# A recommender kernel: the first attention layer's products of 128 by 128 written as four of 64 by 64

## What was changed

The history term and the product term each become four products with 64 rows and 64 columns of weights. Even columns (partitions 0 to 63 of the input) are summed in `p_h0`, odd ones (64 to 127) in a second bank, and the first and the second half of the moving columns go to the lower and the upper 64 output partitions. The item term is issued once for each bank with half of the columns. ReLU runs once for each bank, and the second layer's two products each wait for one of them. The second bank is the one that held the exponentials and a copied rank; both now live in SBUF.

```diff
+        rank_now = sb("rank_now", [P, TILES])
...
+        e_now = sb("e_now", [P, E_COLS])
...
-        p_score, p_e = bank("p_score"), bank("p_e")
+        p_score, p_h0_odd = bank("p_score"), bank("p_h0_odd")
+        p_h0_of = [p_h0[:, 0:NH], p_h0_odd[:, 0:NH]]
...
-                nc.scalar.activation(p_e[:, 0:E_COLS], unit_scores[:, s, :], ACT.Exp,
+                nc.scalar.activation(e_now[:, 0:E_COLS], unit_scores[:, s, :], ACT.Exp,
...
-                nc.scalar.activation(h0[:, s, :], p_h0[:, :], ACT.Relu, bias=b0[:, :]).then_inc(relu0_done[s], 1)
+                for c, done in enumerate((relu0_half[s], relu0_done[s])):
+                    nc.scalar.activation(h0[:, s, c * NH:(c + 1) * NH], p_h0_of[c], ACT.Relu, bias=b0[:, :]).then_inc(done, 1)
...
-                pe.wait_ge(relu0_done[s], g if s == 1 else g + 1)
-                for q in range(2):
-                    last = nc.tensor.matmul(p_h1[q * 2 * A1:(q + 1) * 2 * A1, 0:NH], w1[:, :], h0[:, s, q * NH:(q + 1) * NH],
+                for c, done in enumerate((relu0_half[s], relu0_done[s])):
+                    pe.wait_ge(done, g if s == 1 else g + 1)
+                    last = nc.tensor.matmul(p_h1[c * 2 * A1:(c + 1) * 2 * A1, 0:NH], w1[:, :], h0[:, s, c * NH:(c + 1) * NH],
...
-                nc.tensor.matmul(p_h0[:, :].rearrange("p (k b) -> p k b", k=HALF), w_item[:, :],
-                                 itemT[0:D, bass.ds(t * P, P)].unsqueeze(1).broadcast_to([D, HALF, P]),
-                                 start=True, stop=False)
+                for c in range(2):
+                    nc.tensor.matmul(p_h0_of[c].rearrange("p (k b) -> p k b", k=2), w_item[:, :],
+                                     itemT[0:D, bass.ds(t * P, P)].unsqueeze(1).broadcast_to([D, 2, P]),
+                                     start=True, stop=False)
...
-                nc.tensor.matmul(p_h0[:, :], w_hist[:, :], histT[:, s, :], start=False, stop=False)
+                pe.sem_inc(pe_passed, 1)
+                for q in range(2):
+                    for c in range(2):
+                        nc.tensor.matmul(p_h0_of[c][q * A0:(q + 1) * A0, :], w_hist[c * D:(c + 1) * D, c * A0:(c + 1) * A0],
+                                         histT[c * D:(c + 1) * D, s, q * NH:(q + 1) * NH], start=False, stop=False)
                 pe.wait_ge(product_ready[s], g + 1)
-                nc.tensor.matmul(p_h0[:, :], w_product[:, :], productT[:, s, :],
-                                 start=False, stop=True).then_inc(layer0_done[s], 1)
-
+                pe.sem_inc(pe_passed, 1)
+                for q in range(2):
+                    for c in range(2):
+                        last = nc.tensor.matmul(p_h0_of[c][q * A0:(q + 1) * A0, :], w_product[c * D:(c + 1) * D, c * A0:(c + 1) * A0],
+                                                productT[c * D:(c + 1) * D, s, q * NH:(q + 1) * NH], start=False, stop=True)
+                last.then_inc(layer0_done[s], 1)
...
-                nc.vector.tensor_copy(p_rank.unsqueeze(1), rank_in[:, slot, :]).then_inc(rank_passed, 1)
+                nc.vector.tensor_copy(rank_now[:, :].unsqueeze(1), rank_in[:, slot, :]).then_inc(rank_passed, 1)
...
-                nc.vector.tensor_tensor(weighted[:, 0:D, 0:UNIT].rearrange("p d c -> p c d"), rows, p_e[:, 0:UNIT].unsqueeze(2).broadcast_to([P, UNIT, D]),
+                nc.vector.tensor_tensor(weighted[:, 0:D, 0:UNIT].rearrange("p d c -> p c d"), rows, e_now[:, 0:UNIT].unsqueeze(2).broadcast_to([P, UNIT, D]),
```

More of the change, by code:

```diff
@@ L247, in build_recommender @@
         p_features = p_score[:, SLOTS * UNIT:SLOTS * UNIT + F_DIM + HISTORY]
-        p_rank = p_e[:, N - TILES:N]
         p_order = [p_h0, p_h1]
-        p_records = [p_features[:, F_DIM:], p_e[:, 0:HISTORY]]
+        p_records = [p_features[:, F_DIM:], p_h0_odd[:, 0:HISTORY]]
         p_items = [p_T, p_h0]
@@ L319, in build_recommender @@
         layer0_done = slot_sems("layer0_done")
+        relu0_half = slot_sems("relu0_half")
         relu0_done = slot_sems("relu0_done")
@@ L586, in _ @@
                 act.dma_start(ids[:, n, :], per_row(table_ids)).then_inc(ids_loaded, 16)
-            for counted in (*copied, *relu0_done, *relu1_done, *scored, z_ready):
+            for counted in (*copied, *relu0_half, *relu0_done, *relu1_done, *scored, z_ready):
                 act.sem_inc(counted, 1)
@@ L843, in layer2 @@
                 for k in range(HALF // 2):
-                    last = nc.tensor.matmul(p_score[:, s * UNIT:(s + 1) * UNIT].rearrange("p (q k h) -> p k q h", q=2, k=2)[:, k, :, :],
+                    last = nc.tensor.matmul(p_score[:, s * UNIT:(s + 1) * UNIT].rearrange("p (q k c) -> p k c q", q=2, k=2)[:, k, :, :],
                                             h1[:, s, k * P:(k + 1) * P], w2[:, :], start=True, stop=True)
@@ L1203, in mark_rows @@
                 nc.vector.tensor_tensor(row_one_hot[:, 0, :, :], across[:, :].unsqueeze(1).broadcast_to(place_by_row),
-                                        p_rank.unsqueeze(2).broadcast_to(place_by_row), ALU.is_equal).then_inc(row_marked, 1)
+                                        rank_now[:, :].unsqueeze(2).broadcast_to(place_by_row), ALU.is_equal).then_inc(row_marked, 1)
             found = top[:, :, :].rearrange("p s c -> p (s c)")
@@ L1341, in flash @@
                 dve.sem_inc(dve_passed, 1)
-                nc.vector.tensor_copy(weighted[:, D:, 0:UNIT], p_e[:, 0:UNIT].unsqueeze(1))
-                nc.vector.tensor_tensor(weighted[:, :, UNIT], pooled[:, :], p_e[:, UNIT:E_COLS].broadcast_to([P, D + 1]), ALU.mult)
-                nc.vector.tensor_tensor(weighted[:, 0:D, 0:UNIT].rearrange("p d c -> p c d"), rows, p_e[:, 0:UNIT].unsqueeze(2).broadcast_to([P, UNIT, D]),
+                nc.vector.tensor_copy(weighted[:, D:, 0:UNIT], e_now[:, 0:UNIT].unsqueeze(1))
+                nc.vector.tensor_tensor(weighted[:, :, UNIT], pooled[:, :], e_now[:, UNIT:E_COLS].broadcast_to([P, D + 1]), ALU.mult)
+                nc.vector.tensor_tensor(weighted[:, 0:D, 0:UNIT].rearrange("p d c -> p c d"), rows, e_now[:, 0:UNIT].unsqueeze(2).broadcast_to([P, UNIT, D]),
                                         ALU.mult).then_inc(flash_step, 1)
```

## The computation

```
hist = hist_W[history_seq]                      # 1024 x 200 x 64
t = i_emb[:, None, :]
feat = concatenate([hist, tb, hist * t, hist - t], axis=-1)
h = relu(feat @ aW0 + ab0)                      # 256 -> 64
h = relu(h @ aW1 + ab1)                         # 64 -> 32
scores = (h @ aW2 + ab2)[..., 0]                # masked where history_seq == 0
w = softmax(scores, axis=-1)
pooled = einsum('bl,bld->bd', w, hist)
x = concatenate([u_emb, i_emb, c_emb, d_emb, user_dense, item_dense, pooled], axis=-1)
h = relu(x @ mW0 + mb0)                         # 244 -> 256
h = relu(h @ mW1 + mb1)                         # 256 -> 128
return sigmoid((h @ mW2 + mb2)[..., 0])
```

## The kernel as it stood

| | |
|---|---|
| time, median of 3 runs (lowest to highest) | 544.91 us (543.89 to 546.49) |
| the profiled execution's own time | 543.27 us |
| its span in the profile | 541.5 us |
| TensorE busy | 429.8 us, 79% |
| GpSimd busy | 390.1 us, 72% |
| VectorE busy | 309.1 us, 57% |
| ScalarE busy | 160.4 us, 30% |
| mean granted TensorE clock | 0.84 of full |

### Profiler output for the unedited kernel

How to read it: one execution, slowest core, us unless ns; L and a number is a source line. 1 busy time by engine, 2 the same in 40 slices (tenths; PEclk the granted TensorE clock), 3 DMA queues, 4 the chain that set the end, 5 groups by cost and what they waited for, 6 DMA issues and landing times.

```text
span 541.5 us, 8031 instructions
## 1 busy us (share of the span) xinstructions
PE 429.8 (79%) x1589; PEld 227.6 (42%) x1590; DVE 309.1 (57%) x1027; ACT 160.4 (30%) x421; POOL 390.1 (72%) x427
## 2 busy tenths in 40 slices
PE   1547889898889788888599799699886888759985
PEld 1527544444445344344244354335442334324444
DVE  8662367665775577656646567354753664333443
ACT  5111133432333142432224223222331224122241
POOL 7777777777777777777777777777777777777710
PEclk9956897998898999998969988957897669685595
DMA  6931111111111111111111111111111111111100
GB/s 86 60 36 29 28 31 28 28 26 27 27 27 27 28 26 27 27 28 27 26 25 28 28 27 27 28 26 27 27 28 27 27 25 28 27 28 27 27 9 1
DMA packets 20628, 15.52 MB, mean 29 GB/s; under 512 B 13389, under 2 KB 13889, under 8 KB 20577
## 3 DMA queue, kind: packets, MB, share of 16 engines
q0 software_dynamic: 13120, 13.46, 15.9%
q1 hardware_dynamic: 7025, 1.59, 1.6%
q10 hardware_dynamic: 432, 0.01, 0.0%
HBM read 15.00 MB, written 0.00 MB: 28 GB/s over the span
## 4 chain that ended last, share of the span: by engine, by line
POOL 49%; issue 23%; PE 16%; DVE 5%; DMA 3%; ACT 3%; POOLq 1%; DVEq 1%; ACTq 0%; SPq 0%
POOL hist L526 49%; PE p_h L863 2%; PE p_h L870 2%; PE p_score L881 1%; DMA features<-in_L_rec_item_W,ids_clamped 1%; PE p_misc L901 1%; PE p_h L872 1%; PE p_h L835 1%; PE p_score L844 1%; ACT wins L603 1%; DMA history<-in_r_history_seq 1%; PE p_score L787 1%; PE p_T L856 1%; DVE top L1215 1%; DVE unsorted L1220 1%
## 5 line engine op out<-in xcount | busy, mean ns | idle before, releaser
L526 POOL DMA_INDIRECT hist<-in_L_rec_hist_W,index_head x393 | 371.3, 945 | 120.9 <-issue 118.2
L1370 DVE TENSOR_TENSOR productT<-p_T,itemT 128x512 f32<-128x512 f32 x56 | 38.7, 692 | 105.9 <-ACT histT L646 66.7
L872 PE MATMUL p_h<-productT,w_product 128*128 128x512 f32 x112 | 72.2, 733 | 10.8 <-DVE productT L1370 10.8
L870 PE MATMUL p_h<-histT,w_hist 128*128 128x512 f32 x112 | 76.9, 774 | 0.0
L863 PE MATMUL p_h<-itemT,w_item 64*128 x112 | 73.8, 743 | 0.0
L856 PE MATMUL p_T<-identity,hist 128*128 128x128 f32 x224 | 38.0, 297 | 37.9 <-DMA hist<-in_L_rec_hist_W,index_head 28.5
L1344 DVE TENSOR_TENSOR weighted<-hist,p_e 128x512 f32<-128x512 f32 x57 | 60.9, 1068 | 0.0
L844 PEld LDWEIGHTS p_score<-w,h 128*128 128x128 f32 x228 | 35.2, 221 | 56.3 <-issue 40.9
L835 PE MATMUL p_h<-h,w 128*64 128x256 f32 x228 | 41.2, 441 | 21.7 <-ACT h L651 21.7
L640 ACT ACTIVATE p_e<-unit_scores,neg_max 128x9 f32<-128x9 f32 x57 | 15.5, 271 | 135.9 <-DVE neg_max L1336 135.9
L856 PEld LDWEIGHTS p_T<-identity,hist 128*128 128x128 f32 x224 | 28.1, 151 | 57.6 <-issue 43.7
(11 more groups left out here) (180 smaller groups left out, 439.8 us busy)
## 6 DMA issues: line engine op xcount, KB each, us to landing
hist<-in_L_rec_hist_W,index_head POOLq DMA_INDIRECT x393, 2.4
history<-in_r_history_seq SPq DMA_DIRECT2D x1, 800.0 KB, 5.0
features<-in_L_rec_user_W,ids_clamped POOLq DMA_INDIRECT x8
features<-in_L_rec_item_W,ids_clamped POOLq DMA_INDIRECT x8
mw<-in_L_rec_mW SPq DMA_DIRECT2D x1, 128.0 KB
extra_index<-index_head SPq DMA_DIRECT2D x8, 0.1 KB
hist<-extra_rows SPq DMA_DIRECT2D x8, 4.0 KB
features<-in_r_user_dense SPq DMA_DIRECT2D x1, 100.0 KB
```

The costliest lines, as they stand in the source:

```text
L526: pool.indirect_dma_start(hist[:, unit, k, :], None, hist_W, bass.IndirectOffsetOnAxis(ap=index[:, k:k + 1], axis=0),).then_inc(semaphore, 16)
L870: nc.tensor.matmul(p_h0[:, :], w_hist[:, :], histT[:, s, :], start=False, stop=False)
L872: nc.tensor.matmul(p_h0[:, :], w_product[:, :], productT[:, s, :], start=False, stop=True).then_inc(layer0_done[s], 1)
L1370: nc.vector.tensor_tensor(productT[:, s, :].rearrange("p (k b) -> p k b", k=HALF), p_T[:, :].rearrange("p (k b) -> p k b", k=HALF), itemT[ ...
```

## Timing with the edit

Slower: a run takes 3.6% more time than it did.

The changed kernel takes 564.49 us (median of 4 runs, 561.05 to 565.19) against 544.42 us for the kernel before (median of 4, 543.89 to 546.49). The ratio is 1.0361, with a 95% interval of 1.034 to 1.0383: slower by 20 us. This ratio and those further down are estimated with their intervals from the single runs, so they differ a little from the quotient of two medians. The profiled execution of the changed kernel took 565.19 us, its span is 563.4 us; before, the span was 541.5 us.

What follows compares the result with a forecast made beforehand. GpSimd's gather preparation was taken to pace the kernel, TensorE only the end. Tail savings of 1.0 + 0.85 + 0.15 = 2.0 us took 544.9 to 542.9 us, put at 542.6 for less half clock; range 540.2 to 544.9 us.

Steps and rivals of the forecast that it cites:

- one line of the sum: Exponentials and rank, moved to SBUF: they keep their sizes, counted as nothing in the forecast's sum.
- the weaker of its two ways to the other side: Gathers on GpSimd: multiplies with two SBUF inputs hold them up; no size given, slower in all 0.07.
- GpSimd paces the kernel: Most of the span: GpSimd prepares 393 row gathers, one every 1.25 us, and waits for almost nothing.
- the loss of some 50 us of TensorE's busy time: TensorE over most of the span: shorter products cut some 50 us of busy time, only lengthening its waits.
- the quadrants share the array: History and product terms: if quadrants overlap, each falls to about 0.65 us, from 1.10 and 1.02 us.
- The other way named for a slow result: TensorE: four products don't share the array, terms take about 2 us each, about 600 us; slower in all 0.07.
- the 2 us of the tail: Tail on TensorE: 1.0 + 0.85 + 0.15 = 2.0 us saved, from 544.9 to 542.9 us.
- the two terms of the last unit: Last unit's history and product terms: about 0.65 us each, 0.45 + 0.4 us saved.
- TensorE catching up before it: Before the last unit: TensorE is about 1 us late, and three shorter units catch up that 1 us.
- the split ReLU: Last unit: one more fixed part on ScalarE, but half the second layer starts early; 0.15 us saved.

## Review

### Why the prediction was wrong

The forecast was 542.6 us, a gain of about 2 us; measured were 564.5 us.

**The step that failed was one line of the sum: that the exponentials and the rank keep their sizes and lie in SBUF, which costs nothing.** VectorE's multiply of history rows by exponentials (1.07 us, 57 times) and its compare with the rank (1.22 us, six times in the loop) had one SBUF and one PSUM input; the change gives them two SBUF inputs. The instructions are not longer, but a gather whose preparation begins on GpSimd well before such an instruction is over ends only 0.69 us (multiply) or 0.82 us (compare) after it, and takes up to 1.74 us and, with the rank alone moved, up to 1.99 us instead of 0.94. **The main cause of the 20 us is that these held gathers make the 393 gathers 17.9 us longer** (mean 990 ns against 945), on an engine that waits for others for only 3 us between them, so all of it reaches the end: the last gather begins 19.2 us later.

Four kernels show it. With only the exponentials moved to SBUF the kernel took 558.6 us, 2.1% longer than before (1.4 to 2.7%), and with only the rank moved 549.1 us, 0.9% longer (0.5 to 1.2%). With both moved and TensorE's products left alone it took 3.09% longer (2.57 to 3.61%), the changed kernel beside it 3.23% (2.74 to 3.73%); its granted clock was 0.79 to 0.81 and the changed kernel's 0.71 to 0.73, so the lower clock is not what costs the 3%. With all of the new products but both buffers in PSUM the kernel took 549.4 us, 0.7% longer than before (0.4 to 1.0%), the mean gather was 945 ns again and the last one began at 517.5 us instead of 535.5.

The Trainium skill, "SBUF — State Buffer", section "Who interferes with whom", says that a VectorE instruction with two SBUF inputs contends with a GpSimd instruction that reads SBUF, and that the order of issue decides which of the two is held off. For the gathers the traces agree: one that began 0.04 us before the multiply kept its 0.94 us, one that began 0.04 us after its start took 1.73 us. That the multiply is held off when the gather comes first no run shows; it took 1.08 us in both cases. That section also says that a `tensor_tensor` was not seen to stall DMAs in a probe, and infers that the preparation of descriptors needs the write side; for these indirect gathers the measurement says otherwise (15.2 us under this `tensor_tensor`), and it decides.

The prediction did name this mechanism, as the weaker of its two ways to the other side, and gave it no price. An estimate of the price was possible: 57 multiplies of 1.07 us against a gather every 1.25 us, and about 1.07 − 0.25 us of their length in which a gather may begin and be held. That gives a chance of 0.8/1.25 and a mean hold of 0.4 us, so an estimate of 57 x 0.65 x 0.4 = 15 us; 15.2 us were found, in 33 held gathers. The 0.25 us is known only from the trace of the changed kernel; with the whole 1.07 us for it the estimate is 26 us, a clear loss as well.

**What held: GpSimd paces the kernel.** The expectation that shorter products bring nothing before the last gather is borne out by the kernel with the new products and PSUM operands, whose gathers run from 26.0 to 517.5 us, against 25.2 to 516.3 us before. What did not come is the loss of some 50 us of TensorE's busy time that was expected beside it: 431.9 us there and 438.6 us in the changed kernel, against 429.8 us, at a granted clock of 0.74 and 0.73 against 0.84.

**What held: the quadrants share the array.** A term was forecast at about 0.65 us and takes 0.67 and 0.62 us at full clock. The other way named for a slow result, four products one after the other and 600 us, did not come about. This is the same sharing that two products on 64 columns each showed before (0.65 us for four records of 256 columns). The Trainium skill, "TensorE: Matmul & The Clock Gate", section "Measured speedup vs the span model", lists such gains for tiles of 32 rows and columns, up to 10.6 times for sixteen of them, and counts about 4 ns of issue for each tile. Here four tiles of 64 by 64 start within 20 ns of each other and gain 1.6 to 1.7 times.

**What missed by its size: the 2 us of the tail.** The forecast took 0.85 us of them from the two terms of the last unit, 1.0 us from TensorE catching up before it and 0.15 us from the split ReLU. They were worked out from an execution whose last unit ran at full clock. The chain of waits of the changed kernel at its last unit (start us, us, what):

```profile
544.84 0.62 PE p_h L878
...
545.47 0.41 PE p_h L878
...
545.90 0.41 PE p_h L884
...
546.33 0.41 PE p_h L884
...
546.75 0.05 PE p_h_odd L884
...
546.82 0.48 ACT h L655
```

The two terms take 546.80 − 544.84 = 1.96 us at a granted clock of 0.50, and the old ones took 525.66 − 523.70 = 1.96 us at 1.00: half the columns at half the clock. The work was saved; the clock took it back. At equal clock the saving shows in the terms. The kernel with only the rank in SBUF kept the old products and ran its tail at 0.50:

```profile
530.78 1.92 PE p_h L871 x2
532.70 1.72 PE p_h L873 x2
...
534.44 0.69 ACT h L652
```

Its two terms take 3.6 us. What this is worth to the whole tail is less plain. At a granted clock of about 0.5, the time from the start of the last gather to the end is 29.9 us in this kernel and 28.2 us in the one with only the exponentials in SBUF; the changed kernel, profiled twice, has 27.9 and 27.0 us. The catching up can't be told from the spread: the last unit's transposes begin 4.3 and 3.4 us after the start of the last gather in the changed kernel, and 2.9 to 6.1 us after it in the five kernels with the old products. The split ReLU did its part: the second layer begins 0.64 us after the last product (546.80 to 547.44) instead of 0.87 us (525.66 to 526.53).

Over the span the granted clock was 0.71 to 0.75 in all 18 runs with the small products and 0.79 to 0.84 in all runs without them. It is one of two levels, 1.2 or 2.4 GHz, at any time, so the smaller number means more time at the lower one. How the shorter products lower it no run here tells.

### What to carry to other kernels

Before moving an operand of a VectorE instruction from PSUM to SBUF, look at what its other inputs are: with two in SBUF it can hold up a gather that GpSimd begins to prepare under it, and where gathers pace the kernel, each hold reaches the end. It shows in neither engine's median: look at the longest and the mean of GpSimd's instructions, and count the holds as the chance that one begins under the instruction times the mean rest of it. A bank of PSUM that holds nine numbers in each partition may be what keeps the gathers at their usual length; freeing one for faster products is only worth it where those products are on the path.

### What the runs showed of the hardware

The delay is one-sided and regular. The VectorE instruction keeps its length (1060 to 1101 ns for 57 multiplies, 1060 to 1084 ns before), and the gather ends 0.68 to 0.69 us after it whether it began 0.03 or 0.77 us into it; after a compare it is 0.81 to 0.82 us. The operand's place makes the difference: of the gathers that began under the same multiply with its second input in PSUM, 37 in the kernel before, none took more than 0.95 us.

The kernel before has a spread of its own: 542.25 to 549.65 us over its runs here. Part of such a spread can come from the tail. With the old products in their old order, the time from the last gather to the end was 25.2 and 25.5 us in the two profiled executions whose clock was 1.00 in the ten microseconds after that gather, and 28.2 and 29.9 us in the two where it was about 0.50 there. The clock is not all of it: the kernel with the second network's first layer moved has 27.4 us at 0.99. A saving of 2 us in a tail on TensorE is smaller than what this clock gives and takes.
